# B's product in the state's own buffer, an in-place scan, and the hidden values scaled on ScalarE

### What does this kernel compute?

```python
# Mamba: D_IN = 512 channels, 16 states, 384 steps
xc = silu(conv(x_in));  dbc = xc @ W_x
dt, Bm, Cm = dbc[..., :16], dbc[..., 16:32], dbc[..., 32:]
delta = softplus(dt @ W_dt + b_dt)
def step(h, inp):
    u, d, b, c = inp
    dA = exp(d[..., None] * A)
    h = h * dA + (d * u)[..., None] * b[:, None, :]
    y = einsum('bds,bs->bd', h, c)
    return h, y
y = (ys + xc * D) * silu(z) @ W_out
...
# experts, twice
for _ in range(2):
    zn = rmsnorm(z, norm_w)
    combine = combine_weights(zn)             # [T, 8]
    h = silu(einsum('td,efd->tef', zn, w1))   # 8 experts, 512 wide
    y = einsum('tef,edf->ted', h, w2)
    z = z + einsum('ted,te->td', y, combine)
```

### What was edited?

Four things change. The product with B goes to `ST`, the buffer of the state itself, and the scan then runs in place there. The broadcast rows of B pass through three banks (2, 0, 1 by turns) instead of one. `h_scale` becomes a ScalarE activation (Copy with a scale) instead of a VectorE operation. And the lists of stages of all engines are put in another order; the stages in them are the same, except that `h_scale` stands in ScalarE's list.

```diff
-        DB = MP[:, 0:2, :].rearrange("p b n -> p (b n)")[:, 0:HM * T]
...
+        def b_rows(s):
+
+            return MP[:, (2, 0, 1)[s % 3], 0:T]
...
                 elif stage == "cast":
                     s, = k
-                    if s:
-                        pe.wait_ge(db_made, 2 * (S * i + s))
-                    else:
+                    if s >= 3:
+                        pe.wait_ge(db_made, 2 * (S * i + s - 2))
+                    elif s == 1 and i:
+                        pe.wait_ge(znt_low[0], i)
+                    elif s == 0:
                         pe.wait_ge(picked, 1)
                         pe.wait_ge(bc_split, i + 1)
                         pe.wait_ge(xb_made, M * i + M)
-                    matmul(MP[:, 2, 0:T], PICK[:, s:s + 1].to_broadcast([P, P]), BC3[:, :], 0, 1).then_inc(b_cast, 1)
+                    matmul(b_rows(s), PICK[:, s:s + 1].to_broadcast([P, P]), BC3[:, :], 0, 1).then_inc(b_cast, 1)
...
+                elif stage == "h_scale":
+                    n, half = k
+                    own = slice(2 * half, 2 * half + 2)
+                    act.wait_ge(hi_made, NX * i + n + half + 1)
+                    a.activation(HF[:, own, :], HF[:, own, :], ACT.Copy, scale=HSCALE[:, 0:1]).then_inc(h_scaled, 1)
...
                     if s == 0 and half == 0:
                         dve.wait_ge(du_made, i + 1)
+                    if half == 0 and s >= RING:
                         if i:
-                            dve.wait_ge(znt_low[0], i)
-                            dve.wait_ge(znt_high[0], i)
-                    if n or half:
-                        dve.wait_ge(scanned, 2 * n + half)
-                    v.tensor_tensor(DB.rearrange("p (m t) -> p m t", m=HM), DU[:, own, :],
-                                    MP[:, 2, 0:T].unsqueeze(1).to_broadcast([P, HM, T]), ALU.mult).then_inc(db_made, 1)
+                            dve.wait_ge(y_summed, 16 * (S * (i - 1) + s - RING + 1))
+                        else:
+                            dve.wait_ge(y_in_psum, s - RING + 2)
+                    v.tensor_tensor(ST[:, s % RING, own, :], DU[:, own, :],
+                                    b_rows(s).unsqueeze(1).to_broadcast([P, HM, T]), ALU.mult).then_inc(db_made, 1)
                 elif stage == "scan":
...
-                    if half == 0 and s >= RING:
-                        if i:
-                            dve.wait_ge(y_summed, 16 * (S * (i - 1) + s - RING + 1))
-                        else:
-                            dve.wait_ge(y_in_psum, s - RING + 2)
-                    v.tensor_tensor_scan(wide(ST[:, s % RING, own, :]), wide(DA[:, n % DAS, own, :]), DB, 0.0,
+                    state = wide(ST[:, s % RING, own, :])
+                    v.tensor_tensor_scan(state, wide(DA[:, n % DAS, own, :]), state, 0.0,
                                          ALU.mult, ALU.add).then_inc(scanned, 1)
...
-                elif stage == "h_scale":
-                    n, half = k
-                    own = slice(2 * half, 2 * half + 2)
-                    dve.wait_ge(hi_made, NX * i + n + half + 1)
-                    v.tensor_scalar(HF[:, own, :], HF[:, own, :], HSCALE[:, 0:1], None, ALU.mult).then_inc(h_scaled, 1)
```

More of the change, by code:

```diff
@@ L53 @@
     "SP": """
[L54 to L59, removed]
+        w2_plain.1 w1_load.0 w1_load.1 w1_load.2 w2_plain.3 w1_load.3 w1_load.4 w1_load.5 w1_load.6 w1_load.7
+        w2_plain.5 w2_load.0 w2_load.2 c_rows w2_load.4 w1_again.0 w2_load.6 w1_again.1 w1_again.2 c_load.0
+        w1_again.3 txt_load+ x_load+ c_load.1 c_load.2 c_load.3 w1_again.4 c_load.4 c_load.5 w1_again.5
+        w1_again.6 c_load.6 c_load.7 w1_again.7 w2_again.0 w2_again.2 c_load.8 c_load.9 w2_again.4 w2_again.6
+        c_load.10 c_load.11 c_load.12 c_load.13 w2_plain.7 c_load.14 c_load.15 c_rows+ c_load.0+ c_load.1+
+        c_load.2+ c_load.3+ c_load.4+ c_load.5+ c_load.6+ c_load.7+ x_load++ c_load.8+ c_load.9+
     """,
@@ L62 @@
         project.0 project.1 project.2 project.3 mix.0 mix.1 turn_mixed mix_out turn_x2.0 turn_x2.1 widen_x.0
[L63 to L70, removed]
+        widen_x.1 widen_x.2 widen_x.3 dbc delta.0 delta.1 delta.2 delta.3 widen_z.0 cast.0 widen_z.1 cast.1
+        cast.2 widen_z.2 cast.3 cast.4 widen_z.3 y_add.0 y_add.1 project.0+ cast.5 cast.6 y_add.2 y_add.3 cast.7
@@ new lines @@
+        y_add.4 cast.8 project.1+ project.2+ y_add.5 y_add.6 project.3+ cast.9 cast.10 mix.0+ mix.1+ y_add.7
+        cast.11 turn_mixed+ mix_out+ y_add.8 y_add.9 y_add.10 turn_x2.0+ cast.12 cast.13 turn_x2.1+ cast.14
+        y_add.11 y_add.12 cast.15 y_add.13 widen_x.0+ y_add.14 widen_x.1+ y_add.15 widen_x.2+ y_add.16
+        widen_x.3+ mamba_out.0 mamba_out.1 dbc+ mamba_out.2 delta.0+ delta.1+ delta.2+ delta.3+ widen_z.0+
+        cast.0+ turn_z.0.0 turn_z.0.1 turn_z.0.2 widen_z.1+ up.0.0 cast.1+ cast.2+ up.0.1 logits.0 up.1.0 up.1.1
@@ L71 @@
+        cast.3+ up.2.0 down.0.0 down.0.1 widen_z.2+ cast.4+ down.0.2 up.2.1 down.1.0 down.1.1 down.1.2 up.3.0
+        up.3.1 cast.5+ down.2.0 cast.6+ up.4.0 down.2.1 down.2.2 down.3.0 up.4.1 down.3.1 down.3.2 up.5.0
+        cast.7+ up.5.1 cast.8+ up.6.0 down.4.0 up.6.1 down.4.1 down.4.2 up.7.0 down.5.0 down.5.1 down.5.2
+        cast.9+ down.6.0 down.6.1 cast.10+ down.6.2 up.7.1 cast.11+ widen_z.3+ down.7.0
     """,
     "ACT": """
-        tok_exp.0 tok_exp.1 tok_exp.2 ew_exp tok_exp.3 a_prep ytt x2t.0 x2t.1 tap.0 tap.1 tap.2 u.0 tap.3 u.1
@@ L74 @@
[L74 to L78, removed]
@@ L79 @@
-        silu.0.1 ln+ hi.0.0 silu.0.2 silu.0.3 hi.0.1 silu.1.0 silu.1.1 y_init+ silu.1.2 silu.1.3 silu.2.0
-        silu.2.1 decay.0+ hi.2.0 silu.2.2 silu.2.3 hi.2.1
+        tok_exp.0 tok_exp.1 tok_exp.2 tok_exp.3 ew_exp ytt x2t.0 x2t.1 tap.0 tap.1 a_prep tap.2 u.0 u.1 tap.3
+        u.2 u.3 dt abs.0 abs.1 abs.2 abs.3 ex ln sz.0 w1_split.0 w1_split.1 decay.0 decay.1 sz.1 w1_split.2 sz.2
+        w1_split.3 y_init decay.2 decay.3 w1_split.4 sz.3 tok_exp.0+ decay.4 decay.5 tok_exp.1+ decay.6
+        w1_split.5 w1_split.6 decay.7 tok_exp.2+ tok_exp.3+ w1_split.7 decay.8 w2_split.0 ytt+ decay.9 decay.10
@@ new lines @@
+        decay.11 x2t.0+ decay.12 decay.13 decay.14 decay.15 x2t.1+ tap.0+ tap.1+ w2_split.2 w2_split.4 tap.2+
+        tap.3+ u.0+ u.1+ u.2+ u.3+ w2_split.6 dt+ abs.0+ abs.1+ abs.2+ abs.3+ ex+ sz.0+ ln+ high.0 decay.0+
+        decay.1+ silu.0.0 silu.0.1 silu.0.2 hi.0.0 silu.0.3 h_scale.0.0 silu.1.0 hi.0.1 silu.1.1 h_scale.0.1
+        lg_exp.0 decay.2+ y_init+ silu.1.2 sz.1+ silu.1.3 decay.3+ silu.2.0 silu.2.1 silu.2.2 silu.2.3 hi.2.0
+        h_scale.2.0 hi.2.1 h_scale.2.1 silu.3.0 silu.3.1 silu.3.2 silu.3.3 silu.4.0 silu.4.1 decay.4+ decay.5+
@@ L81 @@
+        hi.4.0 silu.4.2 silu.4.3 silu.5.0 h_scale.4.0 hi.4.1 silu.5.1 sz.2+ silu.5.2 h_scale.4.1 silu.5.3
+        silu.6.0 decay.6+ silu.6.1 silu.6.2 silu.6.3 decay.7+ hi.6.0 h_scale.6.0 hi.6.1 h_scale.6.1 silu.7.0
+        silu.7.1 decay.8+ silu.7.2 silu.7.3 decay.9+
     """,
     "DVE": """
-        mask tok_kv.0 tok_kv.1 tok_kv.2 tok_kv.3 pick tok_y.0 tok_y.1 w1_max.0 w1_max.1 w1_max.2 tok_stats
-        tok_norm w1_max.3 tok_x2 w1_max.4 w1_max.5 w1_max.6 w1_max.7 conv.0 conv.1 conv.2 conv.3 w2_max.0
@@ L85 @@
[L85 to L94, removed]
+        tok_kv.0 mask tok_kv.1 tok_kv.2 tok_kv.3 tok_y.0 tok_y.1 w1_max.0 w1_max.1 tok_stats w1_max.2 pick
@@ new lines @@
+        tok_norm tok_x2 w1_max.3 w1_max.4 w1_max.5 conv.0 w1_max.6 conv.1 conv.2 conv.3 w2_max.0 w1_max.7 w1_top
+        w2_max.2 bc xb.0 w2_max.4 xb.1 xb.2 w1_scale xb.3 ope del db.0.0 db.0.1 w2_max.6 w2_top db.1.0 db.1.1
+        db.2.0 scan.0.0 scan.0.1 scan.1.0 scan.1.1 db.2.1 db.3.0 scan.2.0 scan.2.1 scan.3.0 db.3.1 tok_kv.0+
+        scan.3.1 db.4.0 scan.4.0 db.4.1 db.5.0 db.5.1 w2_scale scan.4.1 db.6.0 scan.5.0 tok_kv.1+ scan.5.1
+        db.6.1 db.7.0 scan.6.0 tok_kv.2+ scan.6.1 db.7.1 db.8.0 scan.7.0 tok_kv.3+ db.8.1 tok_y.0+ scan.7.1
@@ new lines @@
+        tok_y.1+ db.9.0 scan.8.0 scan.8.1 db.9.1 tok_stats+ scan.9.0 scan.9.1 tok_norm+ db.10.0 db.10.1 db.11.0
+        tok_x2+ scan.10.0 scan.10.1 scan.11.0 db.11.1 db.12.0 scan.11.1 db.12.1 scan.12.0 scan.12.1 db.13.0
+        db.13.1 db.14.0 db.14.1 scan.13.0 scan.13.1 db.15.0 scan.14.0 db.15.1 scan.14.1 scan.15.0 scan.15.1
+        conv.0+ conv.1+ finish.0 finish.1 conv.2+ conv.3+ out_stats.0 out_stats.1 bc+ out_stats.2 xb.0+ xb.1+
+        out_norm xb.2+ xb.3+ ope+ zn.0.0 zn.0.1 zn.0.2 del+ low.0 db.0.0+ db.0.1+ z db.1.0+ db.1.1+ scan.0.0+
@@ new lines @@
+        scan.0.1+ scan.1.0+ db.2.0+ shift.0 db.2.1+ scan.1.1+ scan.2.0+ db.3.0+ weigh.0 scan.2.1+ db.3.1+
+        add.0.0 add.0.1 add.0.2 add.1.0 add.1.1 add.1.2 db.4.0+ scan.3.0+ scan.3.1+ db.4.1+ add.2.0 add.2.1
+        db.5.0+ scan.4.0+ scan.4.1+ db.5.1+ scan.5.0+ add.2.2 db.6.0+ scan.5.1+ add.3.0 scan.6.0+ add.3.1
+        add.3.2 db.6.1+ add.4.0 db.7.0+ scan.6.1+ add.4.1 add.4.2 db.7.1+ add.5.0 add.5.1 add.5.2 scan.7.0+
```

(75 more changed lines are left out.)

13 lines of the change are left out of this document (7 added, 6 removed).

### What does the profiler show before the change?

The page is one execution under the profiler, slowest core; times in us unless marked ns, Lnnn a source line. Parts: engine busy times, 40 slices in busy tenths (PEclk is TensorE's granted clock), DMA queues, the critical chain, the costliest instruction groups (busy, mean ns, idle before and its releaser), DMA issues. The chain is left out here.

```text
span 1709.6 us, 24171 instructions
## 1 busy us (share of the span) xinstructions
PE 1531.2 (90%) x8696; PEld 1078.4 (63%) x8696; DVE 1369.0 (80%) x2117; ACT 1097.9 (64%) x1727; POOL 855.6 (50%) x490
## 2 busy tenths in 40 slices
...
GB/s 271 85 110 55 16 24 139 102 107 21 93 142 77 70 31 128 115 107 21 91 145 81 66 28 134 113 107 21 93 142 74 67 20 136 117 100 10 1 1 10
DMA packets 46148, 139.62 MB, mean 82 GB/s; under 512 B 5690, under 2 KB 26684, under 8 KB 45900
## 3 DMA queue, kind: packets, MB, share of 16 engines
...
## 5 line engine op out<-in xcount | busy, mean ns | idle before, releaser
L440 PE MATMUL YP<-W,HH 128*128 128x256 f16 (+1 forms) x3840 | 628.4, 315 | 7.3 <-POOL HH L1168 5.5
L440 PEld LDWEIGHTS YP<-W,HH 128*128 128x128 f16 (+1 forms) x3840 | 509.5, 135 | 98.1 <-POOL HH L1168 12.0
L440 PE MATMUL HP<-ZNT,W 128*128 128x384 f16 x3072 | 552.6, 332 | 11.4 <-ACT HF L738 9.5
L1129 POOL TENSOR_TENSOR ST<-ST,CB 128x1536 f32<-128x1536 f32 x128 | 449.4, 3511 | 94.9 <-DVE ST L939 94.3
L939 DVE TENSOR_TENSOR_SCAN ST<-DA,MP 128x768 f32<-128x768 f32 x256 | 448.1, 1751 | 19.8 <-ACT DA L712 5.1
L1168 POOL TENSOR_TENSOR HH<-HF,HH 128x768 f16<-128x768 f32 x128 | 218.0, 1730 | 461.1 <-DVE HF L1011 461.1
L440 PEld LDWEIGHTS HP<-ZNT,W 128*128 128x128 f16 x3072 | 301.2, 99 | 227.1 <-issue 29.9
L712 ACT ACTIVATE DA<-DEL,CHAN 128x383 f32<-128x383 f32 x512 | 270.7, 602 | 51.3 <-DVE ST L939 50.5
L926 DVE TENSOR_TENSOR MP<-DU,MP 128x768 f32<-128x768 f32 x256 | 245.1, 957 | 15.6 <-PE MP L440 3.6
L738 ACT ACTIVATE HH<-HP,UNSCALE 128x384 f32<-128x384 f32 x256 | 142.6, 578 | 169.5 <-PE HP L440 88.0
L1058 DVE SCALAR_TENSOR_TENSOR Z<-YP,COMB,Z 128x256 f32<-128x256 f32 x384 | 166.9, 475 | 82.1 <-PE YP L440 81.3
...
## 6 DMA issues: line engine op xcount, KB each, us to landing
...
CB<-rows_c SPq DMA_DIRECT2D x128, 192.0 KB, 3.1
...
```

What stands on the lines that cost most here:

```text
L440: return nc.tensor.matmul(out_, lhsT, rhs, start=(k == 0), stop=(k == n - 1))
L1129: g.tensor_tensor(ST[:, s % RING], ST[:, s % RING], CB[:, n % CBS, :].unsqueeze(1).to_broadcast([P, M, T]), ALU.mult).then_inc(hc_made, 1)
```

### What were the times without the change?

| | before |
|---|---|
| median of 3 runs | 1714.91 us (1710.92 to 1716.37) |
| the profiled execution | 1711.41 us, its span 1709.6 us |
| TensorE (PE) busy | 1531.2 us, 90% of the span |
| VectorE (DVE) busy | 1369.0 us, 80% |
| ScalarE (ACT) busy | 1097.9 us, 64% |
| GpSimd (POOL) busy | 855.6 us, 50% |
| mean granted clock of TensorE | 0.953 |

### What happened to the run time?

New time over old: 1.0553, so slower.

The change makes the kernel slower: 1810.41 us (median of 4 runs, 1804.07 to 1813.18) against 1713.53 us of the kernel before (now of 4 runs), a ratio of 1.0553 with a 95% interval of 1.0531 to 1.0574. The profiled execution took 1811.86 us, its span is 1810.0 us.

A forecast was written before the change was run, and what follows sets the result against it. The prediction took TensorE to have most of the work, idling 174 us over 1700 us. It summed 22 us of bank wait and 5 us of key-value wait to 27 us gained, so 1688 us, range 1658 to 1720 us.

The forecast's parts named there:

- the scan would stay near 1751 ns: VectorE's scan, run in place: same element count, only the operand's place changes, so near 1751 ns.
- has the room on average: ScalarE, on top of about 1098 us of 1710, was to have room for the 128 added scaling copies.
- the 120 estimated: ScalarE's added time for 128 scaling copies, from an existing copy of that shape at 936 ns: 120 us more.
- The slower side that the prediction named: ScalarE's copies delay hidden-value evictions; a third, 40 us, reaches TensorE, giving about 1728 us; chance of slower 0.15.
- The relief of VectorE by 7%: VectorE loses 96.7 us of scaling; relieved by 7%, it may give back a third of the key-value wait, 5 us.
- TensorE's wait for the one bank of B's rows: TensorE's wait for B's product before broadcasts: 14.8 us in 800 us, 22 us over the steady part, nearly all removed.
- The key-value wait: TensorE's wait for the key-value product on busy VectorE: 11.2 us in 800, 17 us by scale, 5 us perhaps regained.
- The product kept its length: VectorE's product with B, now written to the state's buffer: same element count, expected near its old time.
- The ring of three buffers: The state's buffers, held from the product on, a few us longer; three were expected to bear it.
- The tail after the last scan: The stretch after the last scan: taken as matmuls alone, expected to stay.
- The start-up up to the second item's first scan: The kernel's start-up: counted as unchanged.

### Why was the prediction wrong?

It forecast 1688 us, with a range of 1658 to 1720 us, and faster; the kernel takes 1810.41 us, 5.5% slower than the 1713.53 us before.

**The main cause.** The product with B moved from PSUM to the state's buffer, and with it the scan's second input. In these runs a VectorE scan with both inputs in SBUF didn't run while GpSimd ran one of its products or subtractions. In the changed kernel 122 of 256 scans began under such an operation, took 2817 ns on average instead of 1753, and ended 1.61 us after GpSimd's end; the free ones took 1759 ns. That made VectorE's time in scans 126 us longer. With the move alone, in the lists of before, the kernel took 1907.1 us. With all of the change but its lists it took 1930.5 us, and with one input of the scan then taken from PSUM, still in place, 1758.5 us: 172 us for that one input. In the changed kernel with its own lists, an operation of the scan's length with only a small SBUF input gave 1760.1 us, so about 50 of the 97 us lost are this exclusion. How the other 45 to 47 us divide between the scaling on ScalarE and the new lists stays open.

The Trainium skill ("SBUF — State Buffer", section "Who interferes with whom") states it as a rule: a VectorE instruction with two SBUF inputs contends with a GpSimd instruction that reads SBUF, the one that issues second is blocked until the first ends, and with at most one SBUF input, outside the 2-port performance modes, there is no contention. The traces agree for the scan: 2817 ns on average with two SBUF inputs, an end 1.61 us behind GpSimd's, and 1753 ns with one input in PSUM.

**The step that failed** is the one that the scan would stay near 1751 ns "since only the place of the operand changes". The place was the cost: the scan took 2263 ns on average. The trace before had a sign of it: the scaling, from SBUF to SBUF, has a minimum of 595 ns, a median of 616, a maximum of 2865 and a mean of 766, while the scan lies between 1735 and 1755 ns:

```profile
L1011 DVE TENSOR_SCALAR HF<-HF,HSCALE x128: 595/616/2865, 228.3 to 1689.1; 128x768 f32<-128x768 f32 x128
```

(minimum, median and maximum in ns, first and last start in us). A mean a quarter above the median, beside a group that doesn't spread at all, says that one of them is held back by something that the other is free of. Split by what GpSimd did at their start, the 32 scalings begun under one of its operations took 1155 ns and the other 96 took 636 ns. The scaling reads only one large tensor from SBUF, so two such inputs are not the only case of it.

**The second step that failed** is that ScalarE "has the room on average" for the scaling. The size was right, 118.7 us for the 120 estimated, and ScalarE was busy only 68% of the span. But the scaling is a link of a chain, high part, scaling, low part on GpSimd, second matmuls, and ScalarE's queue also empties the banks of the hidden values. The scaling on ScalarE alone made the kernel 55 us slower: TensorE's wait for low parts rose from 5.5 to 42.9 us and those for the evictions of the hidden values from 11.4 to 24.2 us. In the changed kernel the wait for low parts is 8.9 us, and those for the evictions are 34.3 us. The slower side that the prediction named, a third of the copies or 40 us reaching TensorE by late evictions, is borne out in part: the evictions came later, by 13 and 23 us of waits, but the low parts weren't named. It was set down as the less likely case, and had nothing of the scan. The Trainium skill ("Perfetto Trace Analysis", section "Optimizing Scalar/DVE Operations") has moving work to ScalarE as something that may make sense where VectorE is saturated; here VectorE was 80% busy, and the move alone lost 55 us.

**The relief of VectorE by 7%** didn't come: its busy time went from 1369.0 to 1395.3 us, as 126 us of stalled scans replaced 97 us of scaling.

**The other steps**, most of them right. TensorE's wait for the one bank of B's rows, which was to go nearly whole, went: the 14.8 us in the 800 us from 500 to 1300 us are gone, and over the whole span 52.3 us of waits for this product became 15.9. The key-value wait, which was to shrink by a third, fell from 11.2 to 5.5 us in those 800 us, though over the whole span it rose from 16.9 to 21.6 us. What the banks were worth in time is seen in the old lists without the exclusion: with the scaling on ScalarE, three banks gave 1758.5 us and one gave 1768.8, so about 10 us where the prediction had 22. In the changed kernel TensorE's idle time rose by 68.8 us all the same. The product kept its length (940 ns against 957). The ring of three buffers, which the prediction had as enough, was no limit: VectorE's products waited 8.4 us in all for the accumulating DMA. The tail after the last scan kept its length, 187.3 against 189.3 us, though it isn't matmuls alone as the prediction had it: before the change VectorE was busy 57.0 us of it. The start-up up to the second item's first scan, counted as unchanged, missed: it got 28.6 us longer, and 11.9 us longer with the scans replaced by operations that GpSimd doesn't hold back, so 16.7 us of it go with the exclusion.

**The new lists** repaired more than they cost as long as the exclusion is there: the same code took 1930.5 us in the old ones and 1810.4 us in the new. Without the exclusion the old and the new lists gave 1758.5 and 1760.1 us, with different operations in the scan's place.
